# First banks as one accumulation with the weight flag read later, two units by tiles, and a new order of the helpers' work

## Chip, cores and metric

The kernel runs on one core of one Trainium2 chip. The metric is device time of one execution in microseconds (us). Engines are named as in the profile: PE is TensorE (PEld its weight loads), DVE is VectorE, ACT is ScalarE, POOL is GpSimd, SP the queue that issues the DMAs.

## The reference, cut to what matters

Three layers on 4 x 256 tokens of width 256, each with a normalisation ahead of it and a residual sum behind it: a gated feed-forward layer (hidden width 704, integer weights with a zero point and one scale a row), a gated recurrent layer (a scan along the sequence), and the feed-forward layer again, with the same weights.

```python
def _qlinear(x, wq, scale):
    W = (wq.astype(jnp.float32) - ZERO_POINT) * scale[:, None]
    return jnp.einsum('bsd,hd->bsh', x, W)
...
x = x + 0.5 * ffn(layernorm(x))      # qlinear(silu(gate) * up, wq_down, s_down)
x = x + attn(layernorm(x))           # gate, scan, rms-normed g * silu(o), Wo
x = x + 0.5 * ffn(layernorm(x))
```

## The kernel before, in words

**Precision by halves.** Each float32 operand is split into a high part of TensorE's fast float32 kind and a low remainder. `xt_hi`, `xt_lo` are the halves of the normalised, transposed input, `hp` holds both halves of the hidden values, `w_gu`, `w_gu_lo` and `w_dn`, `w_dn_lo` those of the weights. A product is the sum of a high and a low product. A third and a fourth with the weights' low halves are needed only if a weight is too wide for the high part. ScalarE squares the integer weights and sums them (`check_squares`), GpSimd takes the maximum (`check`), and TensorE loads this number into a register (`load_flag`) and branches on it: flag 0 for the first banks, flag 1 for the other gate and up weights, flag 2 for the down weights.

**Tiles.** Tokens are eight tiles of 128, four pairs of 256, two groups of 512. A unit `(f, g, m)` is one of eleven blocks of 128 gate or up rows for group `g` of feed-forward layer `f`; its bank of PSUM holds 512 columns. The banks go round: four of `ring`, and for the first six units two of `pair_ps` as well. Units 0 to 5 of group 0 begin before the whole group is there: `early_high(p, m)` and `early_low(p, m)` are the high and low products of pair `p`, 256 columns, two steps of 128 rows each. Before the change each half bank is an accumulation of its own, and `early_low(1, m)` stands behind flag 0, in a branch whose other side does the units again.

**Helpers.** For each unit pair ScalarE makes a SiLU of the gate (`silu_gate`), VectorE the product with the up half (`h_product`), ScalarE its high part (`h_high`), and VectorE or GpSimd its low part (`h_lo`; the tuple `H_LO_BY_DVE` says which). `silu_gate` and `h_product` give the unit's bank back. `down_begin` and `down_end` are the down products of a pair: the first eight of the 22 steps and the other fourteen. VectorE scales the result (`ffn_evac`), one of VectorE and GpSimd adds it (`add_ffn`), and the next layer's statistics follow: `layer_stats`, `layer_variance`, a power on GpSimd (`layer_rstd`), `layer_shift`, ScalarE's `normalise`, TensorE's `transposes`, ScalarE's `xt_high`, VectorE's `xt_low`. In the recurrent layer `attn_unit(p, j)` are a pair's three inputs, `scan`, `gated_output`, `gated_high` and `gated_lo` make the values of `out_pair`. `scale_w_o` puts the norm's weight into the output weight.

**What sets the order.** Every engine has its queue written out by hand, one call a line, and works through it strictly; semaphores tie the queues together. A call that waits holds all calls behind it on its engine.

Of the kernel before, what the change touches and what calls it, by code (L numbers as in the profile page):

```python
# [67 lines left out]
ATTN_ORDER = ((0, 0), (0, 1), (0, 2), (1, 1), (1, 0), (1, 2), (2, 1), (2, 0), (2, 2), (3, 0), (3, 1), (3, 2))  # L68
# [5 lines left out]
def macaron_kernel(nc, x_in, w_gu_in, w_down_in, scales_in, s_down_in, w_attn_in, out):  # L74
    with ExitStack() as ctx:
# [218 lines left out]
        def _(pool):  # L294
# [104 lines left out]
            h_lo(0, 0, 3)  # L399
            check(2)  # L400
            h_lo(0, 1, 0)
            h_lo(0, 1, 1)
            layer_rstd(1, 0)
            attn_weights_low(1)
            attn_weights_low(2)
            h_lo(0, 1, 2)
            h_lo(0, 1, 3)
            h_lo(0, 1, 4)
            layer_rstd(1, 1)
            layer_rstd(1, 2)  # L410
            sum_of_squares(0)
            add_ffn(0, 3)
            layer_rstd(1, 3)
            gated_lo(0)
# [7 lines left out]
            sum_of_squares(3)  # L422
            out_rms(2)
            out_rms(3)
            layer_rstd(2, 2)
            layer_rstd(2, 3)
            h_lo(1, 0, 0)
            h_lo(1, 0, 1)
            h_lo(1, 0, 2)
            h_lo(1, 0, 3)  # L430
            h_lo(1, 0, 4)
            h_lo(1, 1, 0)
            h_lo(1, 1, 1)
            h_lo(1, 1, 2)
            h_lo(1, 1, 3)
            h_lo(1, 1, 4)
            add_ffn(1, 1)
            add_ffn(1, 2)

        @block.scalar  # L440
        def _(act):
# [127 lines left out]
            cast(0)  # L569
# [13 lines left out]
            silu_gate(0, 0, 2)  # L583
            h_high(0, 0, 0)
            normalise(0, 3)
            silu_gate(0, 0, 3)
            xt_high(0, 2)
            xt_high(0, 3)
            h_high(0, 0, 1)
            silu_gate(0, 0, 4)  # L590
            h_high(0, 0, 2)
            silu_gate(0, 0, 5)
            h_high(0, 0, 3)
            silu_gate(0, 1, 0)
# [5 lines left out]
            attn_weights_high(0)  # L600
            h_high(0, 1, 0)
            silu_gate(0, 1, 2)
            h_high(0, 1, 1)
            attn_weights_high(1)
            attn_weights_high(2)
            silu_gate(0, 1, 3)
            normalise(1, 0)
# [4 lines left out]
            silu_gate(0, 1, 5)  # L612
            h_high(0, 1, 4)
            h_high(0, 1, 5)
            tail_copy(0, 1)
            attn_weights_high(GATES)
            normalise(1, 1)
            silu_of_i(0)
            tanh_of_f(0)
            square_of_g(0)  # L620
            forget_gate(0)
            xt_high(1, 1)
            normalise(1, 2)
            silu_of_i(1)
            silu_of_o(0)
            xt_high(1, 2)
            tanh_of_f(1)
            gated_high(0)
            forget_gate(1)
            square_of_g(1)  # L630
            normalise(1, 3)
            silu_of_o(1)
            xt_high(1, 3)
            silu_of_i(2)
            gated_high(1)
            tanh_of_f(2)
            forget_gate(2)
            square_of_g(2)
            silu_of_o(2)
            normalise(2, 0)  # L640
            tanh_of_f(3)
            forget_gate(3)
            silu_of_i(3)
            gated_high(2)
# [371 lines left out]
        def _(pe):  # L1016
# [255 lines left out]
            with pe.Else():  # L1272
                first_units_again()
# [143 lines left out]
```

## Time and profile before

| | us |
|---|---|
| median of 3 runs (106.81 to 107.77) | 107.57 |
| the profiled execution's own time | 107.38 |
| its span, from the first to the last record | 105.5 |
| TensorE busy in the span | 99.6 (94%) |
| VectorE busy | 81.1 (77%) |
| ScalarE busy | 71.7 (68%) |
| GpSimd busy | 55.1 (52%) |

The rows quoted further down are of the one profiled execution, and their times count from the start of its span. Matmuls overlap one another, so that a stream of them is read by the distance between starts and not by the duration of one. "Idle before" in brackets is the time that an engine stood still ahead of a row, with what released it.

### The profile page before, as it was taken

What the parts mean: (1) busy time and instruction counts of PE and PEld (TensorE: products, weight loads), DVE (VectorE), ACT (ScalarE), POOL (GpSimd) and SP (SyncE); (2) the same over time, 40 slices, a digit from 0 to 9 for tenths busy, and PEclk for the clock granted to TensorE, in tenths of its full rate; (3) what the DMA queues carried; (4) which work ended last, traced back from release to release, by engine and by line L of the source; (5) the groups of instructions that cost most, each with busy time, mean ns of one, the idle gap of its engine ahead of it and who ended that gap; (6) DMA issues with size and microseconds to landing.
All of it is one profiled execution on the core that took longest, in us unless ns stands there. A gap on an engine that the chain in (4) does not pass through costs nothing.

```text
span 105.5 us, 1997 instructions
## 1 busy us (share of the span) xinstructions
PE 99.6 (94%) x656; PEld 89.6 (85%) x656; DVE 81.1 (77%) x185; ACT 71.7 (68%) x131; POOL 55.1 (52%) x62
## 2 busy tenths in 40 slices
PE   6989899999999899999999999999999999999970
PEld 6969778777988699999999999888887888889970
DVE  0599799889999976989788998898766538446651
ACT  5099899999664974957777579842889799067000
POOL 3221986853439994054360925705072976945640
PEclk9999999999999999999999999999999999999999
DMA  2999950000000000000000000000000000000155
GB/s 76 270 353 380 370 237 12 0 6 0 3 3 6 0 0 0 6 0 0 0 0 6 0 0 3 0 6 0 3 0 0 6 0 0 0 6 0 49 172 182
DMA packets 3517, 5.69 MB, mean 54 GB/s; under 512 B 432, under 2 KB 2608, under 8 KB 3376
## 3 DMA queue, kind: packets, MB, share of 16 engines
q1 hardware_dynamic: 3504, 5.51, 15.2%
q8 instruction: 9, 0.15, 0.5%
q14 instruction: 4, 0.03, 0.1%
HBM read 4.46 MB, written 1.05 MB: 52 GB/s over the span
## 4 chain that ended last, share of the span: by engine, by line
PE 68%; ACT 9%; DVE 6%; DMA 5%; issue 4%; SPq 3%; POOL 2%; DVEq 0%; ACTq 0%
PE ring L1062 17%; PE pair_ps L1155 14%; PE ring L1100 12%; PE ring L1106 12%; PE pair_ps L1062 7%; DMA w_gu_raw<-w_gu_in 5%; PE xt_ps L1040 5%; ACT hp L507 2%; ACT silu_g L498 2%; ACT xn L475 2%; POOL rstd L354 1%; SPq L268 1%; PE xt_ps L1155 1%; DVE w_o L791 1%; ACT squares L457 1%
## 5 line engine op out<-in xcount | busy, mean ns | idle before, releaser
L361 POOL TENSOR_TENSOR hp<-h,hp 128x512 fp32r<-128x512 f32 x18 | 25.1, 1408 | 14.0 <-ACT hp L507 14.0
L1106 PE MATMUL ring<-xt_lo,w_gu 128*128 128x512 f32 x76 | 24.3, 401 | 0.0
L1100 PE MATMUL ring<-xt_hi,w_gu 128*128 128x512 f32 x76 | 23.8, 394 | 0.1
L1155 PEld LDWEIGHTS pair_ps<-w_dn,hp 128*128 128x128 f32 x165 | 21.0, 191 | 1.3 <-issue 0.8
L1155 PE MATMUL pair_ps<-w_dn,hp 128*128 128x256 f32 x165 | 21.9, 285 | 0.2 <-ACT hp L517 0.2
L749 DVE SCALAR_TENSOR_TENSOR h<-ring,scales,silu_g 128x512 f32<-128x512 f32 (+1 forms) x23 | 17.0, 748 | 5.9 <-ACT silu_g L498 3.9
L498 ACT ACTIVATE silu_g<-ring,scales 128x512 f32<-128x512 f32 (+1 forms) x23 | 15.7, 685 | 6.8 <-PE ring L1106 6.7
L354 POOL TENSOR_TENSOR rstd<-var_eps,neg_half 128x2 f32<-128x2 f32 x12 | 9.0, 750 | 16.8 <-DVE var_eps L702 16.6
L1100 PEld LDWEIGHTS ring<-xt_hi,w_gu 128*128 128x128 f32 x76 | 14.0, 188 | 3.4 <-issue 0.5
L1106 PEld LDWEIGHTS ring<-xt_lo,w_gu 128*128 128x128 f32 x76 | 13.2, 189 | 2.8 <-issue 0.7
L475 ACT ACTIVATE xn<-x,shift,rstd 128x256 f32<-128x256 f32 x20 | 10.9, 595 | 5.5 <-DVE shift L729 5.4
L1062 PE MATMUL ring<-xt_hi,w_at_hi 128*128 128x256 f32 x48 | 14.0, 292 | 0.0
L1062 PE MATMUL ring<-xt_hi,w_at_lo 128*128 128x256 f32 x48 | 13.6, 282 | 0.0
L1062 PE MATMUL ring<-xt_lo,w_at_hi 128*128 128x256 f32 x48 | 13.6, 282 | 0.0
L507 ACT CAST hp<-h 128x512 fp32r<-128x512 f32 x20 | 12.0, 616 | 2.0 <-DVE h L749 1.9
L695 DVE BATCH_NORM_STATS2 stats<-x 128x6 f32<-128x256 f32 x24 | 9.1, 417 | 2.5 <-DMA x<-x_in 2.0
L1062 PEld LDWEIGHTS ring<-xt_hi,w_at_hi 128*128 128x128 f32 x48 | 9.2, 191 | 0.4 <-issue 0.2
L1062 PEld LDWEIGHTS ring<-xt_lo,w_at_hi 128*128 128x128 f32 x48 | 9.2, 191 | 0.0
L1062 PEld LDWEIGHTS ring<-xt_hi,w_at_lo 128*128 128x128 f32 x48 | 9.2, 191 | 0.0
L736 DVE TENSOR_TENSOR xt_lo<-xt_ps,xt_hi 128x512 fp32r<-128x512 f32 x11 | 7.4, 683 | 1.5 <-ACT xt_hi L482 1.5
L482 ACT CAST xt_hi<-xt_ps 128x512 fp32r<-128x512 f32 x11 | 6.4, 582 | 2.0 <-PE xt_ps L1040 1.9
L1040 PE MATMUL xt_ps<-ident,xn 128*128 128x128 f32 x44 | 6.7, 276 | 0.4 <-ACT xn L475 0.4
(86 smaller groups left out, 162.9 us busy)
## 6 DMA issues: line engine op xcount, KB each, us to landing
w_gu_raw<-w_gu_in SPq DMA_DIRECT2D x4, 256.0 KB, 4.1
w_at_raw<-w_attn_in SPq DMA_DIRECT2D x1, 1024.0 KB, 10.3
x<-x_in SPq DMA_DIRECT2D x3, 256.0 KB, 4.1
w_dn_raw<-w_down_in SPq DMA_DIRECT2D x1, 768.0 KB, 7.3
out<-x SPq DMA_DIRECT2D x3, 256.0 KB, 2.3
w_gu_raw<-w_gu_in SPq DMA_DIRECT2D x1, 384.0 KB, 5.5
x<-x_in SPq DMA_DIRECT2D x2, 128.0 KB, 2.1
out<-x SPq DMA_DIRECT2D x2, 128.0 KB, 2.2
```

The source lines that it names most:

```text
L354: pool.tensor_tensor(rstd[:, pair_tiles(p)], var_eps[:, pair_tiles(p)], neg_half[:, :], ALU.pow).then_inc(rstd_ready, 1)
L361: pool.tensor_tensor(hp[:, FULL + c, cols], h32[:, n % SLOTS, :], hp[:, c, cols].bitcast(F32), ALU.subtract).then_inc(h_lo_by_pool, 1)
L475: last = act.activation(xn[:, t, :], x[:, t, :], ACT.Identity, bias=shift[:, t:t + 1], scale=rstd[:, t:t + 1])
L498: act.activation(silu_g[rows(c), n % SLOTS, :], row(bank(u))[src, :], ACT.Silu, scale=scales[src, c:c + 1]).then_inc(silu_ready, 1)
L507: act.copy(hp[:, c, cols], h32[:, n % SLOTS, :]).then_inc(h_hi_ready, 1)
L695: dve.bn_stats(stats[:, t, :], x[:, t, :]).then_inc(stats_done, 1)
L749: dve.scalar_tensor_tensor(out=h32[r, n % SLOTS, :], in0=row(bank(u))[r, :], scalar=scales[r, HC + c:HC + c + 1], in1=silu_g[r, n % SLOTS, :],
L1040: last = pe.transpose(xt_ps[p % 2][:, k, t * P:(t + 1) * P], xn[:, 2 * p + t, k * P:(k + 1) * P], ident[:, :])
L1062: last = pe.matmul(ps, w, v, start=(j == 0), stop=(j == len(parts) - 1))
L1100: pe.matmul(row(bank((f, g, m))), w_gu[:, m, k, :], xt_hi[:, k, cols], start=(k == 0), stop=False)
L1106: last = pe.matmul(row(bank((f, g, m))), w_gu[:, m, k, :], xt_lo[:, k, cols], start=False, stop=(k == KD - 1))
L1155: last = pe.matmul(ps, hp[:, part, cols], w_dn[:, c, :], start=(part == 0), stop=(part == HPARTS - 1))
```

## The change

It has four parts.

- The first banks become one accumulation each: only the first product of a bank starts it and only the last closes it. The low products of pair 1 stand ahead of flag 0, all but each unit's last step (`early_end`). Behind the flag come the products with the weights' low halves, where these are needed (`rest_of_early`), and the six last steps. The branch that did the six units again is gone.
- The high products of pair 0 with units 0 and 1 are done tile by tile, 128 columns at a time (`early_high_tile`), each tile's waiting for its own high half.
- Work changes its engine: `cast(0)` from ScalarE to GpSimd, `cast(2)` from VectorE to ScalarE, `cast(4)` from GpSimd to ScalarE, eight more of the 24 `h_lo` to VectorE (fourteen for six), `add_ffn` of pairs (0, 3), (1, 1) and (1, 2) to VectorE and of (0, 1) to GpSimd, `attn_weights_low(GATES)` to GpSimd, `sum_of_squares(1)` to GpSimd and `sum_of_squares(3)` to VectorE.
- The queues of all five engines but SP are written in another order; `ATTN_ORDER` has units (1, 0) and (1, 1) changed about.

```diff
-ADD_BY_DVE = ((0, 0), (0, 1), (0, 2), (1, 0))
-H_LO_BY_DVE = (2, 4, 5, 11, 17, 23)
+ADD_BY_DVE = ((0, 0), (0, 2), (0, 3), (1, 0), (1, 1), (1, 2))
+H_LO_BY_DVE = (1, 3, 5, 8, 9, 10, 11, 13, 15, 17, 19, 20, 22, 23)
-AT_LO_BY_DVE = (0, 3)
+AT_LO_BY_DVE = (0,)
```

GpSimd's queue:

```diff
             layer_rstd(0, 0)
+            cast(0)
             layer_rstd(0, 1)
+            check(0)
             cast(3)
-            check(0)
             layer_rstd(0, 2)
-            cast(4)
             check(1)
             layer_rstd(0, 3)
+            cast_down(0)
             cast_down(1)
             h_lo(0, 0, 0)
-            cast_down(0)
-            h_lo(0, 0, 1)
-            h_lo(0, 0, 3)
+            h_lo(0, 0, 2)
+            h_lo(0, 0, 4)
             check(2)
+            attn_weights_low(1)
+            attn_weights_low(2)
+            layer_rstd(1, 0)
```

ScalarE's queue:

```diff
-            cast(0)
+            check_squares(0)
             xt_high_first(0)
             xt_high_first(1)
             cast(1)
-            check_squares(0)
             check_squares(1)
+            cast(2)
             check_squares(2)
             xt_high(0, 1)
             check_squares(3)
             check_squares(4)
+            cast(4)
             normalise(0, 2)
             silu_gate(0, 0, 0)
             silu_gate(0, 0, 1)
...
+            h_high(0, 0, 4)
             check_squares(len(PIECES))
...
             check_squares(len(PIECES) + 1)
-            h_high(0, 0, 4)
             h_high(0, 0, 5)
-            silu_gate(0, 1, 1)
             tail_copy(0, 0)
```

VectorE's queue:

```diff
             low(4)
-            low(2)
-            h_product(0, 0, 2)
+            scale_w_o()
+            xt_low(0, 2)
             h_product(0, 0, 3)
-            xt_low(0, 2)
             xt_low(0, 3)
+            h_lo(0, 0, 1)
             h_product(0, 0, 4)
-            h_lo(0, 0, 2)
             h_product(0, 0, 5)
+            h_lo(0, 0, 3)
             h_product(0, 1, 0)
             low_down(0)
-            h_lo(0, 0, 4)
             h_lo(0, 0, 5)
             low_down(1)
             attn_weights_low(0)
-            scale_w_o()
             h_product(0, 1, 1)
             ffn_evac(0, 0)
```

TensorE's functions and queue:

```diff
+            def early_step(part, p, m, k):
+
+                first = part is xt_hi and (p, k) == (0, 0)
+                return pe.matmul(bank((0, 0, m))[:, p, :], w_gu[:, m, k, :], part[:, k, pair_cols(p)], start=first,
+                                 stop=(part is xt_lo and (p, k) == (1, KD - 1)))
...
+            def early_high_tile(t, m):
+
+                if m == 0:
+                    pe.wait_ge((first_hi, xt_hi_ready)[t], 1)
+                if t == 0 and m in piece_at:
+                    pe.wait_ge(gu_cast[piece_at.index(m)], 1)
+                cols = slice(t * P, (t + 1) * P)
+                for k in range(KD):
+                    pe.matmul(bank((0, 0, m))[:, 0, cols], w_gu[:, m, k, :], xt_hi[:, k, cols], start=((t, k) == (0, 0)),
+                              stop=False)
...
+            def early_end(m):
+                early_step(xt_lo, 1, m, KD - 1).then_inc(unit_done, 1)
+
+            def rest_of_early(wide_weights):
+
+                with pe.If(wide_weights >= EXACT_BITS):
+                    for m in range(EARLY):
+                        weight_rest(0, 0, m)
...
-            early_high(0, 0)
-            early_high(0, 1)
+            early_high_tile(0, 0)
+            early_high_tile(1, 0)
+            early_high_tile(0, 1)
+            early_high_tile(1, 1)
             early_high(0, 2)
...
+            early_low(1, 4)
+            early_low(1, 5)
             head_bits = load_flag(0)
-            with pe.If(head_bits < EXACT_BITS):
-                early_low(1, 0)
...
-            with pe.Else():
-                first_units_again()
-
+            rest_of_early(head_bits)
+            early_end(0)
...
+            early_end(5)
+            transposes(0, 2)
             gate_up_high(0, 0, 6)
-            transposes(0, 2)
             gu_bits = load_flag(1)
             gate_up_low(0, 0, 6, gu_bits)
```

## Rows read from the trace of the kernel before

**Rows 1.** Busy time by stretch: length, then each engine, granted clock, DMA share, GB/s

```profile
5.50:14.10 8.60, 7.67 (x58) 7.00 (x58) 7.71 (x28) 8.00 (x19) 4.67 (x8) 1.00 1.02 370
14.10:24.20 10.10, 10.07 (x46) 7.90 (x47) 9.38 (x16) 9.93 (x19) 7.00 (x6) 1.00 0.08 31
24.20:34.80 10.60, 9.99 (x64) 8.45 (x62) 10.17 (x20) 7.17 (x14) 5.82 (x6) 1.00 0.01 3
34.80:102.40 67.60, 67.47 (x468) 62.00 (x468) 51.25 (x117) 45.06 (x80) 36.08 (x34) 1.00 0.03 9
```

**Rows 2.** Timeline of TensorE: start, busy time, line, operation, idle time before

```profile
6.89 1.22 PE L1068 MATMUL ring<-xt_hi,w_gu 128*128 128x256 f32 x8 [0.28 <-issue]
...
11.27 0.64 PE L1068 MATMUL pair_ps<-xt_hi,w_gu 128*128 128x256 f32 x4
12.29 1.22 PE L1068 MATMUL ring<-xt_lo,w_gu 128*128 128x256 f32 x8 [0.38 <-issue]
...
14.13 0.70 PE L1100 MATMUL ring<-xt_hi,w_gu 128*128 128x512 f32 x2
14.67 0.60 PE L1040 MATMUL xt_ps<-ident,xn 128*128 128x128 f32 x4
15.23 0.73 PE L1106 MATMUL ring<-xt_lo,w_gu 128*128 128x512 f32 x2
...
26.44 2.07 PE L1155 MATMUL pair_ps<-w_dn,hp 128*128 128x256 f32 x14 [0.19 <-ACT hp L517]
...
33.73 0.63 PE L1106 MATMUL ring<-xt_lo,w_gu 128*128 128x512 f32 x2
34.78 0.66 PE L1040 MATMUL xt_ps<-ident,xn 128*128 128x128 f32 x4 [0.42 <-ACT xn L475]
...
59.20 0.28 PE L1062 MATMUL ring<-xt_hi,w_at_lo 128*128 128x256 f32 x1
59.53 0.48 PE L1062 MATMUL pair_ps<-w_at_hi,hp 128*128 128x256 f32 x2
```

**Rows 3.** Chain of work that ended last: start, its share of the chain, what

```profile
12.32 1.01 ACT xn L475 x2
13.33 0.67 ACT silu_g L498
...
27.60 0.97 DVE w_o L791
...
35.44 0.46 PE ring L1100 x2
...
37.29 2.95 PE ring L1062 x24
```

**Rows 4.** Timeline of ScalarE

```profile
5.43 0.63 ACT L463 ACTIVATE w_gu<-w_gu_raw 128x512 fp32r<-128x512 int32 x1 [3.21 <-DMA w_gu_raw<-w_gu_in]
...
6.69 0.64 ACT L463 ACTIVATE w_gu<-w_gu_raw 128x512 fp32r<-128x512 int32 x1
7.22 0.71 ACT L457 ACTIVATE squares<-w_gu_raw,neg_zero_point 128x512 bf16<-128x512 int32 x1
...
11.47 0.72 ACT L457 ACTIVATE squares<-w_gu_raw,neg_zero_point 128x512 bf16<-128x512 int32 x1 [0.37 <-DMA w_gu_raw<-w_gu_in]
...
25.68 0.62 ACT L517 CAST hp<-h 64x512 fp32r<-64x512 f32 x1
```

**Rows 5.** Loads of the flag by TensorE's sequencer (count, ns min/median/max, starts), and its reduction

```profile
L1239 PEldq TENSOR_LOAD <-max_sq x3: 306/311/493, 11.3 to 24.7; - x3
...
23.86 0.84 POOL L342 CROSS_LANE_REDUCE max_sq<-sum_sq 128x1 f32<-128x2 f32 x1 [0.21 <-ACT squares L457]
```

**Rows 6.** Operations of one line: count, ns min/median/max, first and last start

```profile
L361 POOL TENSOR_TENSOR hp<-h,hp x18: 1287/1296/1977, 16.6 to 95.7; 128x512 fp32r<-128x512 f32 x18
...
L759 DVE TENSOR_TENSOR hp<-h,tail_hi x4: 690/991/1604, 25.1 to 96.5; 64x512 fp32r<-64x512 f32 x4
...
L791 DVE TENSOR_SCALAR w_o<-w_at_raw,scales x2: 339/872/1405, 27.6 to 28.9; 128x256 f32<-128x256 f32 x2
```

More of the change, by code:

```diff
@@ L581, in _ @@
             silu_gate(0, 0, 1)
[L582 to L594 removed]
+            silu_gate(0, 0, 2)
+            xt_high(0, 2)
+            silu_gate(0, 0, 3)
+            normalise(0, 3)
+            h_high(0, 0, 0)
+            h_high(0, 0, 1)
+            xt_high(0, 3)
+            h_high(0, 0, 2)
+            silu_gate(0, 0, 4)
+            h_high(0, 0, 3)
+            silu_gate(0, 0, 5)
+            silu_gate(0, 1, 0)
+            h_high(0, 0, 4)
+            check_squares(len(PIECES))
             check_squares(len(PIECES) + 1)
[L596 removed]
             h_high(0, 0, 5)
[L598 removed]
             tail_copy(0, 0)
             attn_weights_high(0)
+            attn_weights_high(1)
+            silu_gate(0, 1, 1)
+            silu_gate(0, 1, 2)
             h_high(0, 1, 0)
[L602 removed]
             h_high(0, 1, 1)
[L604 removed]
             attn_weights_high(2)
             silu_gate(0, 1, 3)
+            attn_weights_high(GATES)
             normalise(1, 0)
@@ L894, in _ @@
             normalise(0, 1)
-            cast(2)
             layer_stats(0, 2)
+            low(1)
             layer_variance(0, 2)
@@ L928, in _ @@
             layer_variance(1, 0)
+            layer_shift(1, 0)
             h_product(0, 1, 2)
-            layer_shift(1, 0)
             h_product(0, 1, 3)
             ffn_evac(0, 1)
-            add_ffn(0, 1)
+            h_lo(0, 1, 2)
             xt_low(1, 0)
@@ L936, in _ @@
             layer_stats(1, 1)
+            layer_variance(1, 1)
+            h_lo(0, 1, 3)
             h_product(0, 1, 5)
+            h_lo(0, 1, 4)
+            layer_shift(1, 1)
             h_lo(0, 1, 5)
-            layer_variance(1, 1)
-            layer_shift(1, 1)
-            attn_weights_low(GATES)
+            gate_input(0)
+            scan(0)
             ffn_evac(0, 2)
@@ L958, in _ @@
             scan(1)
-            sum_of_squares(1)
             attn_evac(0)
             gated_output(1)
-            xt_low(1, 3)
             layer_stats(2, 0)
@@ L979, in _ @@
             attn_evac(2)
+            sum_of_squares(3)
             gated_output(3)
+            h_product(1, 0, 0)
             layer_stats(2, 2)
-            h_product(1, 0, 0)
             gated_lo(3)
@@ L996, in _ @@
             h_product(1, 0, 4)
+            h_lo(1, 0, 1)
             h_product(1, 0, 5)
+            h_lo(1, 0, 3)
             h_product(1, 1, 0)
+            h_lo(1, 0, 5)
             h_product(1, 1, 1)
             h_product(1, 1, 2)
-            h_lo(1, 0, 5)
+            h_lo(1, 1, 1)
+            h_lo(1, 1, 2)
             h_product(1, 1, 3)
+            h_product(1, 1, 4)
             ffn_evac(1, 0)
-            h_product(1, 1, 4)
             h_product(1, 1, 5)
+            h_lo(1, 1, 4)
             h_lo(1, 1, 5)
+            add_ffn(1, 0)
             ffn_evac(1, 1)
-            add_ffn(1, 0)
+            add_ffn(1, 1)
             ffn_evac(1, 2)
+            add_ffn(1, 2)
             last_evac(0)
@@ L1063, in product @@
                 return last
+            def early_step(part, p, m, k):
+                first = part is xt_hi and (p, k) == (0, 0)
+                return pe.matmul(bank((0, 0, m))[:, p, :], w_gu[:, m, k, :], part[:, k, pair_cols(p)], start=first,
+                                 stop=(part is xt_lo and (p, k) == (1, KD - 1)))
             def early(part, p, m):
                 for k in range(KD):
-                    last = pe.matmul(bank((0, 0, m))[:, p, :], w_gu[:, m, k, :], part[:, k, pair_cols(p)],
-                                     start=(part is xt_hi and k == 0), stop=(part is xt_lo and k == KD - 1))
-                return last
+                    early_step(part, p, m, k)
             def early_high(p, m):
@@ L1087, in early_low @@
                     pe.wait_ge(xt_lo_ready, p + 1)
-                last = early(xt_lo, p, m)
-                if p == 1:
-                    last.then_inc(unit_done, 1)
+                if p == 0:
+                    early(xt_lo, p, m)
+                else:
+                    early_step(xt_lo, p, m, 0)
+            def early_end(m):
[4 more added lines that the diff above has]
+                        weight_rest(0, 0, m)
             def gate_up_high(f, g, m):
@@ L1307, in _ @@
             attn_unit(0, 1)
-            down(0, 2, dn_bits)
+            down_begin(0, 2)
             attn_unit(0, 2)
+            down_end(0, 2, dn_bits)
             down_begin(0, 3)
```

163 lines of the change are left out of this document (72 added, 91 removed).

## The prediction

> **What bounds the kernel now.** I began with the table by stage [rows 1]: its first number is the length of a stretch, its second TensorE's busy time. From 34.80 us on TensorE is busy 67.47 of 67.60 us, at a granted clock of 1.00 in every stretch, so there the kernel is its matmuls, and no other engine's speed matters unless it makes TensorE wait. Idle time lies in front: 0.93 us up to 14.10 and 0.61 us between 24.20 and 34.80. VectorE is then nearly as full as TensorE (9.38 of 10.10 and 10.17 of 10.60), and ScalarE has 9.93 of 10.10 in the second stretch: the helpers, each in order, decide when TensorE may go on.
>
> Next I read TensorE's own rows for the places where it stands [rows 2]. A 256-column product takes 0.12 us in a stream (24 in 2.95) and a 512-column one 0.23 (two in 0.46) [rows 3]. So I count: 11.27 plus four products is 11.75, the next start is 12.29: 0.54 us, the first flag and its branch. 14.13 follows twelve products from 12.29, 1.44 us, after 0.40. The transposes at 14.67 last to about 15.0 and the next product starts at 15.23: 0.2, the second flag. At 26.44 `down_end(0, 0)` starts some 0.35 late, on a copy of ScalarE. 33.73 plus 0.46 is 34.19, but the transposes of pair (1, 0) start at 34.78: 0.59. The out product of pair 1 starts at 59.53, where 59.20 plus 0.12 gives 59.32: 0.21. All that can be won by order alone is some 2.2 us.
>
> Last the chain of waits [rows 3], to see what stands behind these places. Up to 14.13 it isn't the flag: it is ScalarE's `normalise(0, 2)` at 12.32 and `silu_gate(0, 0, 0)` at 13.33, which frees a bank for unit 6. Ahead of 34.78 it runs through `scale_w_o` on VectorE at 27.60.
>
> **The change part by part.** The profiled execution took 107.38 us, of which the span is 105.5; the median of the three timed runs is 107.57, 0.19 above it. I sum against 107.38 and add that 0.19.
>
> *Tiles.* Four 256-column products become eight of 128 columns. Four transposes of 128 columns are busy 0.60 us and four products of 256 columns 0.64 [rows 2], so a narrow product may cost as much as a wide one, 0.12, or at best half, 0.06: between 0 and 0.48 more. I take 0.09 each, near the transposes' pace without the last one's drain, 0.24 more in all. In return the first two may start when the first tile's high half is there. ScalarE now does `check_squares(0)` ahead of it instead of a cast that took 0.63 [rows 4]; a check of that size has a period of about 0.71, so the two halves come at 6.51 and 6.84 where the second came by 6.79 (TensorE started at 6.89). Two narrow products run at 6.6, six from 6.94, and unit 2 can start at 7.48. But unit 2 waits for `cast(1)` anyway, which started at 6.69 and took 0.64. Result: 0 within 0.1. `cast(0)` goes to GpSimd, where at ScalarE's price it ends at 6.1, between two powers, the second of which starts at 7.0 as before; `cast(2)` goes from VectorE to ScalarE and would end at 8.6, ahead of unit 4 at 9.0. Both are covered by 0.4 us or more; uncovered they would cost what they are late.
>
> *Flag later.* The rest of the first banks' low products, all but one step a unit, now stands ahead of the flag: six products, 0.72 us, cover 0.54 of waiting. TensorE would be through them at 12.45, with the flag checked long before. How far its sequencer reads ahead is shown from one side: the third flag's load was at 24.7 [rows 5], 1.7 us ahead of the product behind it at 26.44. If it reads ahead like that, there is no gap and the six last steps end at 13.2; if not, a gap of 0.5, and 13.7. Neither is paid for, because what comes then is late: see the next part.
>
> *ScalarE in front.* `cast(4)` moves from GpSimd to ScalarE and stands between `check_squares(4)`, which starts when its DMA lands at 11.47 and takes 0.72, and `normalise(0, 2)`. A cast of this size takes 0.63 [rows 4]. So normalising starts at 12.75 instead of 12.32, its two rows take 1.0, `silu_gate(0, 0, 0)` starts at 13.75 and ends 14.42; unit 6 starts at 14.55, 0.42 late. The transposes of pair (0, 2) now go ahead of unit 6, in time that is idle, but then only unit 6's two products, 0.46 us, cover the second flag, which costs about 1.0 from its dispatch (14.13 to 15.23 before). The next products start at 15.5 to 15.6 against 15.23. I take 0.3 late, between 0 and 0.5.
>
> *VectorE, 15 to 24 us.* The two `h_lo` that it did here become two others, so its load is equal, but `scale_w_o` now stands ahead of the last two `xt_low`, with them and three `h_product` queued behind it. If its two halves take 0.4 each, the second `xt_low` ends at 20.5 and TensorE needs it at 20.7. One half took 0.34, the other 1.41 [rows 6]. With the long one `(0, 1, 0)`'s low products wait until 21.4. I take the short one, because GpSimd's next subtraction waits for a ScalarE copy at 18.4. So `down_begin(0, 0)` stays 0.3 late.
>
> *Third flag.* ScalarE runs both checks of the down weights back to back and by my counting on from 18.4 ends them at about 24.95, then one `h_high` and the tail copy (0.62 each [rows 4]), done at 26.2. GpSimd's reduction took 0.84 [rows 5]; behind it the flag needs 0.9, so `down_end(0, 0)` may start at 26.3 to 26.8, against 26.44. I take 26.80: **+0.36**, in which the earlier 0.3 is contained.
>
> *Pair (1, 0).* `scale_w_o`, 1.7 us in its two halves [rows 6], no longer stands between `down_end(0, 0)` and the layer's statistics. By the same counting the pair is evacuated at 28.75; GpSimd has `attn_weights_low(2)` ahead of the power, which returns some 0.35, and `xn` is there at about 33.9. TensorE arrives at 34.19 + 0.36. The gap of 0.59 goes: **-0.59**, and 0 if the chain is a further 0.6 late.
>
> *Attention and the end.* The product at 59.53 waits for the low half of pair 1's gated output. What feeds it comes earlier: `add_ffn(0, 3)` goes to VectorE, where such an operation of two SBUF inputs has 0.69 as its free price against 1.29 on GpSimd [rows 6], and `attn_weights_low(GATES)` and `sum_of_squares(1)` leave VectorE. I take the gap as gone, **-0.21**, and 0 at worst. Past it the order stays dense by the stage table. At the end `add_ffn(1, 2)` comes to VectorE, ahead of `last_evac(0)`: 0.69 us that fit into the 1.3 us of one tile's eleven products. Nothing gained or lost, between -0.2 and +0.2.
>
> Sum: 0.36 - 0.59 - 0.21 = -0.44 us. 107.38 becomes 106.94, and the median 107.1.
>
> **Rivals.** *VectorE and GpSimd hold each other.* The longest of each kind tells it: a `tail` subtraction of VectorE took 0.69 to 1.60 us, a subtraction of GpSimd 1.29 to 1.98, with inputs in SBUF on both [rows 6]. The change takes eight `h_lo` from GpSimd, but sets fourteen on VectorE, where each can stand behind one of GpSimd's. In the first half there are seven, where four stood. If all seven are stretched by 0.5 to 0.9, as the long row is, VectorE owes 3.5 to 6 us between 20 and 42 us; its idle time from 14.10 to 34.80 is 1.15 us, and TensorE's 0.59 and 0.21 can absorb another 0.8. TensorE is late by 1.6 or more: 109.2. It decides from about 3.0 us of stretching, which is +1.08. Against it: GpSimd has fewer of them too, ten instead of eighteen.
>
> The Trainium skill bears on this rival: "GPSIMD Engine Reference", section 1 (Specifications), says that GpSimd's SBUF interfaces are shared with VectorE, with contention where VectorE's instruction has two SBUF inputs. The rows quoted for this rival agree in direction. Should every such pair collide, the rule gives that rival's 109.2; should they rarely meet, my 107.1.
>
> *The front comes out clean.* If the checks end early enough, all the gaps from 14 us on close: 0.2 at the second flag, 0.35 at 26.44, 0.59 and 0.21, together -1.35: 106.2. For it speaks that ScalarE's two checks move behind the `h_high` that TensorE needs. Against it the row of the last DMA at 11.47, behind which ScalarE has a cast more.
>
> *The change does nothing it says for the time.* The flag's gap only moves, from 12.29 to about 12.5. As unit 6 is later still, this leaves 107.1 as it is, and would show only in the rows. It is counted with the forecast.
>
> **How the numbers follow.** Within about 1%, 1.08 us, a measurement of this kernel can't be told from no change; the three runs alone spread by 0.96. My forecast, 107.1, with its own ends 106.6 (the third flag in time) and 107.9 (the long `scale_w_o`, 0.7 to 0.8 late), has 0.50; a clean front 0.30; the two engines holding each other 0.20. So faster 0.30, same 0.50, slower 0.20. The range from 105.9 to 108.7 takes in the clean front with 0.3 for the end and the earliest flag, and the lower part of the slow case up to the point where 0.1 is left out on each side.
>
> **What would show it.** Right: the first wide product of unit 6 starts after 14.3 behind a SiLU of ScalarE; no idle time at 34.2 to 34.8 or ahead of the out product of pair 1; no wait of TensorE from 35 to 102 over 0.1 us. Wrong to the good: unit 6 before 14.1 and `down_end(0, 0)` without idle time. Wrong to the bad: VectorE subtractions over 1.2 us, and TensorE waiting for `xt_lo` or `h_lo` from 20 to 42 us.

## The result, and the profile after

Four runs of the changed kernel have a median of 108.39 us (108.23 to 108.64), four of the kernel before 107.53: the ratio is 1.0097, with a 95% interval from 1.0059 to 1.0135. The change costs 0.9 us, where 0.44 less was forecast. The profiled span grew from 105.5 to 106.3 us. One execution of experiment 14 below, 110.19 us at a granted clock of 0.984, is left out of its ratio.

First the table by stretch, for the same four stretches as in [rows 1]; after the length the second number is TensorE's busy time.

```profile
5.50:14.10 8.60, 8.20 (x64) 7.74 (x65) 8.24 (x27) 8.19 (x19) 4.06 (x7) 1.00 1.01 350
14.10:24.20 10.10, 9.28 (x42) 6.61 (x40) 10.04 (x17) 9.66 (x19) 5.88 (x6) 1.00 0.12 49
24.20:34.80 10.60, 9.71 (x63) 8.75 (x62) 9.58 (x17) 7.33 (x14) 5.33 (x6) 1.00 0.01 2
34.80:102.40 67.60, 67.12 (x470) 61.67 (x469) 58.55 (x126) 45.48 (x81) 25.25 (x26) 1.00 0.03 9
```

Idle time of TensorE is length less busy time. Against [rows 1] it fell by 0.53 us in the first stretch, and rose by 0.79, 0.28 and 0.35 in the others: +0.89 in all, about the measured loss. The granted clock is 1.00, the upper level of 2.4 GHz, in every stretch, so it isn't the clock. Next the places, in TensorE's timeline (start, busy time, line, operation; in brackets the idle time before and its releaser).

```profile
6.86 1.16 PE L1094 MATMUL ring<-xt_hi,w_gu 128*128 128x128 f32 x8 [0.23 <-ACT xt_hi L478]
...
13.89 0.60 PE L1040 MATMUL xt_ps<-ident,xn 128*128 128x128 f32 x4
14.38 0.70 PE L1125 MATMUL ring<-xt_hi,w_gu 128*128 128x512 f32 x2
15.34 0.73 PE L1131 MATMUL ring<-xt_lo,w_gu 128*128 128x512 f32 x2 [0.25 <-issue]
...
22.70 0.70 PE L1125 MATMUL ring<-xt_hi,w_gu 128*128 128x512 f32 x2 [0.57 <-DVE h L741]
...
25.21 1.18 PE L1166 MATMUL pair_ps<-w_dn,hp 128*128 128x256 f32 x8 [0.89 <-POOL hp L361]
...
27.62 0.62 PE L1125 MATMUL ring<-xt_hi,w_gu 128*128 128x512 f32 x2
28.07 1.84 PE L1166 MATMUL pair_ps<-w_dn,hp 128*128 128x256 f32 x14
...
35.16 0.63 PE L1131 MATMUL ring<-xt_lo,w_gu 128*128 128x512 f32 x2
35.76 0.66 PE L1040 MATMUL xt_ps<-ident,xn 128*128 128x128 f32 x4
...
59.93 0.28 PE L1062 MATMUL ring<-xt_hi,w_at_lo 128*128 128x256 f32 x1
60.05 0.40 PE L1062 MATMUL pair_ps<-w_at_hi,hp 128*128 128x256 f32 x2
...
85.14 0.71 PE L1125 MATMUL ring<-xt_hi,w_gu 128*128 128x512 f32 x2 [0.48 <-DVE h L741]
```

Of the gaps of [rows 2] only the second flag's is left (0.25 at 15.34). There is none ahead of the last steps of the first banks, none at `down_end(0, 0)` (28.07 follows 27.62 in the usual 0.45), none ahead of the transposes at 35.76 nor ahead of the out product at 60.05. Three new ones stand in their place: 0.57, 0.89 and 0.48, together 1.94 us. The chain of waits (start, share, what) runs through VectorE just before each:

```profile
20.09 1.79 DVE hp L751
21.89 0.68 DVE h L741
...
23.28 1.30 POOL hp L361
...
82.46 1.65 DVE hp L751
84.23 0.77 DVE h L741
```

L751 is VectorE's `h_lo`, L361 GpSimd's, L741 `h_product`. Here are VectorE's rows:

```profile
20.09 1.79 DVE L751 TENSOR_TENSOR hp<-h,hp 128x512 fp32r<-128x512 f32 x1
21.81 1.53 DVE L741 SCALAR_TENSOR_TENSOR h<-ring,scales,silu_g 128x512 f32<-128x512 f32 x2
23.37 1.74 DVE L751 TENSOR_TENSOR hp<-h,hp 128x512 fp32r<-128x512 f32 x1
...
27.52 0.96 DVE L774 SCALAR_TENSOR_TENSOR w_dn_lo<-w_dn_raw,w_dn 128x768 fp32r<-128x768 int32 x1
28.39 1.79 DVE L790 TENSOR_TENSOR w_at_lo<-w_at_raw,w_at_hi 128x512 fp32r<-128x512 f32 x1
...
82.38 1.72 DVE L751 TENSOR_TENSOR hp<-h,hp 128x512 fp32r<-128x512 f32 x1
84.23 0.76 DVE L741 SCALAR_TENSOR_TENSOR h<-ring,scales,silu_g 64x512 f32<-64x512 f32 x1
```

and GpSimd's:

```profile
20.05 1.29 POOL L361 TENSOR_TENSOR hp<-h,hp 128x512 fp32r<-128x512 f32 x1 [0.39 <-ACT hp L498]
23.28 1.29 POOL L361 TENSOR_TENSOR hp<-h,hp 128x512 fp32r<-128x512 f32 x1 [1.94 <-ACT hp L498]
...
27.59 2.04 POOL L349 TENSOR_TENSOR w_at_lo<-w_at_raw,w_at_hi 128x512 fp32r<-128x512 f32 x1 [2.14 <-ACT w_at_hi L519]
...
82.26 1.30 POOL L361 TENSOR_TENSOR hp<-h,hp 128x512 fp32r<-128x512 f32 x1 [4.39 <-ACT hp L498]
```

Lay them side by side. At 20.05, 23.28 and 82.26 GpSimd starts (with `h_lo(0,0,2)`, `h_lo(0,0,4)` and one of the second layer), and VectorE 0.04 to 0.12 us later. GpSimd takes its free 1.29 or 1.30; VectorE ends 0.54 after GpSimd each time (21.88 and 21.34, 25.11 and 24.57, 84.10 and 83.56), where alone it takes 0.68. At 27.52 it is the other way about: VectorE started first, and GpSimd takes 2.04 instead of 1.29 and ends 1.15 after VectorE (29.63 and 28.48). So the two don't share evenly: the first goes at its own pace, and the second still has all but 0.14 of its free time ahead of it when the first ends (0.54 of 0.68, 1.15 of 1.29). On VectorE `h_product` is queued behind the held subtraction, and `h_product` gives TensorE its bank back: that is the wait at 22.70 and the one at 85.14. The one at 25.21 is put down to GpSimd, which had been done at 24.57; the subtraction that really came last is VectorE's `h_lo(0,0,3)`, ended at 25.11: `down_begin` needs the low halves 0 to 3, and GpSimd's at 23.28 is number 4.

The Trainium skill says the same of who stands: by "SBUF — State Buffer", section "SBUF: two separate sides", the pair of ports is an exclusive lock, and of a GpSimd operation that reads SBUF and a VectorE operation with two SBUF inputs the one that starts first has it for its whole instruction. The trace agrees as to who waits for whom; its rest of 0.54 is a little under the free 0.68.

### The profile page after: what moved, and what is told of

It is laid out like the page before. It is cut to its first block, busy times and chain, and to the rows that moved or that the text cites. A ratio compares the mean times of both kernels' runs of the same rounds, so it can differ in the third digit from the quotient of the medians.

```text
span 106.3 us, 2004 instructions
## 1 busy us (share of the span) xinstructions
PE 99.5 (94%) x660; PEld 89.6 (84%) x660; DVE 89.6 (84%) x193; ACT 72.1 (68%) x132; POOL 42.1 (40%) x53
## 3 DMA queue, kind: packets, MB, share of 16 engines
q1 hardware_dynamic: 3504, 5.51, 15.6%
## 4 chain that ended last, share of the span: by engine, by line
PE 79%; DVE 9%; DMA 3%; ACT 2%; issue 2%; POOL 1%; SPq 1%; DVEq 0%; ACTq 0%
PE pair_ps L1166 19%; PE ring L1062 17%; PE ring L1131 13%; PE ring L1125 12%; PE pair_ps L1062 7%; PE xt_ps L1040 4%; PE ring L1068 3%; DMA w_gu_raw<-w_gu_in 3%; DVE hp L751 3%; DVE h L741 3%; PE pair_ps L1068 2%; PE xt_ps L1166 1%; POOL hp L361 1%; PE ring L1094 1%; DVE xt_lo L728 1%
## 5 line engine op out<-in xcount | busy, mean ns | idle before, releaser
L361 POOL TENSOR_TENSOR hp<-h,hp 128x512 fp32r<-128x512 f32 x10 | 12.9, 1296 | 15.5 <-ACT hp L498 15.5
L741 DVE SCALAR_TENSOR_TENSOR h<-ring,scales,silu_g 128x512 f32<-128x512 f32 (+1 forms) x23 | 17.0, 748 | 2.2 <-ACT silu_g L489 1.8
L489 ACT ACTIVATE silu_g<-ring,scales 128x512 f32<-128x512 f32 (+1 forms) x23 | 15.6, 686 | 3.5 <-PE ring L1131 3.4
L751 DVE TENSOR_TENSOR hp<-h,hp 128x512 fp32r<-128x512 f32 x10 | 10.4, 1048 | 1.5 <-ACT hp L498 1.3
```

What stands on the lines that cost most here:

```text
L361: pool.tensor_tensor(hp[:, FULL + c, cols], h32[:, n % SLOTS, :], hp[:, c, cols].bitcast(F32), ALU.subtract).then_inc(h_lo_by_pool, 1)
L489: act.activation(silu_g[rows(c), n % SLOTS, :], row(bank(u))[src, :], ACT.Silu, scale=scales[src, c:c + 1]).then_inc(silu_ready, 1)
L741: dve.scalar_tensor_tensor(out=h32[r, n % SLOTS, :], in0=row(bank(u))[r, :], scalar=scales[r, HC + c:HC + c + 1], in1=silu_g[r, n % SLOTS, :],
L751: dve.tensor_tensor(lo, h32[r, n % SLOTS, :], hi.bitcast(F32), ALU.subtract).then_inc(h_lo_by_dve, 1)
```

## Experiments

All fifteen ran against the kernel before, in five rounds each; its median was 107.39, 107.33, 107.41 and 107.61 in the four groups, so the ratios are the better measure across groups. My theory was the holding just read; the rivals were VectorE's mere load, and the front (flag, transposes, `cast(4)`).

**1. The early pair back on GpSimd.**

```diff
-H_LO_BY_DVE = (1, 3, 5, 8, 9, 10, 11, 13, 15, 17, 19, 20, 22, 23)
+H_LO_BY_DVE = (5, 8, 9, 10, 11, 13, 15, 17, 19, 20, 22, 23)
```

(and the two calls moved from VectorE's queue to GpSimd's)

> The changed kernel with two subtractions, h_lo(0,0,1) and h_lo(0,0,3), given back to GpSimd, in its queue between (0,0,0), (0,0,2) and (0,0,4). Theory (VectorE's subtraction stands until GpSimd's is over): the two VectorE rows of 1.79 and 1.74 us are gone, down_begin(0,0) starts at 23.4 to 24.0 instead of 25.21, TensorE's 0.57 ahead of 22.70 and 0.89 ahead of 25.21 go; the time falls by 0.7 to 1.2, to about 107.4. Rival (the front is late by ScalarE's cast, and whoever subtracts later is late): down_begin stays at 24.8 or later, because GpSimd now has four subtractions of 1.3 us in a row from 18.4, and the time stays within 0.3 of 108.4.

Measured: 106.82 (ratio 0.9948, 0.9927 to 0.9968), 1.57 less than the changed kernel and more than I had expected. The waits at 22.70 and 25.21 are gone, `down_begin(0, 0)` starts at 23.29. Two subtractions of fourteen turn the loss into a gain.

**2. All six early ones on VectorE.**

```diff
-H_LO_BY_DVE = (1, 3, 5, 8, 9, 10, 11, 13, 15, 17, 19, 20, 22, 23)
+H_LO_BY_DVE = (0, 1, 2, 3, 4, 5, 8, 9, 10, 11, 13, 15, 17, 19, 20, 22, 23)
```

> The changed kernel with all six subtractions of the first group, (0,0,0) to (0,0,5), on VectorE, so that GpSimd has none from 18 to 25 us. Theory: each of them takes 0.69, though VectorE has three more: 4.1 us for six instead of 4.2 for three; down_begin(0,0) starts at about 24.4 instead of 25.21 and the time falls by 0.3 to 0.9. Rival (VectorE is simply overloaded in this stretch): three more operations make it later, down_begin at 27 or so, the time above 109.

Measured: 108.08 (1.0072, 1.0046 to 1.0097). With three more subtractions on VectorE than the change has, and none on GpSimd, it is 0.3 faster than the changed kernel, which the two intervals don't separate, and 1.3 slower than experiment 1. Each takes its free time, as its VectorE rows show:

```profile
19.76 1.28 DVE L748 TENSOR_TENSOR hp<-h,hp 128x512 fp32r<-128x512 f32 x2
...
21.62 0.68 DVE L748 TENSOR_TENSOR hp<-h,hp 128x512 fp32r<-128x512 f32 x1
```

So VectorE's load has a price as well: TensorE still waits 0.22 at 23.24 for an `h_product` that stands behind subtractions, though these meet nothing. The 0.89 ahead of `down_begin` is gone (it starts at 23.91), and the late wait stays (0.49 at 84.42).

**3. The late pair back on GpSimd.**

```diff
             h_product(1, 0, 4)
-            h_lo(1, 0, 1)
             h_product(1, 0, 5)
-            h_lo(1, 0, 3)
```

(and both calls in GpSimd's queue)

> The changed kernel with h_lo(1,0,1) and h_lo(1,0,3) of the second feed-forward layer given back to GpSimd. Theory: the VectorE row of 1.72 us at 82.38 is gone, h_product(1,0,4) is not held, TensorE's 0.48 ahead of 85.14 goes, the time falls by 0.4 to 0.6 to about 107.9. Rival (TensorE waits there because ScalarE's SiLU at 80.98 is late): the wait stays and so does the time.

Measured: 107.57 (1.0027, 1.0011 to 1.0043), 0.82 less than the changed kernel. No wait from 79 to 87; 0.56 and 0.89 stay at the early place.

**4. The front alone, on the kernel before.** One accumulation a bank, flag later, transposes of (0, 2) ahead of unit 6, and the change's order of the first banks' products (not shown); no tiles, nothing else.

```diff
+            early_low(1, 5)
             head_bits = load_flag(0)
-            with pe.If(head_bits < EXACT_BITS):
...
+            rest_of_early(head_bits)
+            early_end(0)
...
+            transposes(0, 2)
             gate_up_high(0, 0, 6)
-            transposes(0, 2)
```

> The kernel before with TensorE's front alone: one accumulation for a bank, low products ahead of the flag, the six last steps behind it, the transposes of pair (0,2) ahead of unit 6; no tiles, all other queues as before. Theory: the flag's wait of 0.54 goes and nothing follows from it, unit 6 still starts at 14.1 behind ScalarE; the time is that of before within 0.3. Rival (the flag was worth its 0.54): faster by 0.4 to 0.6.

Measured: 106.70 (0.9946, 0.9927 to 0.9966). This seemed to say that my zero for the flag was wrong. Experiments 7, 8 and 12 say otherwise.

**5. Both pairs back.** The edits of 1 and 3.

> The changed kernel with two early subtractions, h_lo(0,0,1) and (0,0,3), and two late ones, h_lo(1,0,1) and (1,0,3), back on GpSimd: the edits of the first and the third experiment together. Alone they brought 1.57 and 0.82 us. If the two places of holding are two separate delays of one dense stream: 106.0 to 106.3 us, no wait of TensorE over 0.1 us between 20 and 26 nor between 78 and 86, and the best kernel so far. Rival, the delays overlap (a later part of the order gives a delay back, so that only the larger counts): 106.7 to 106.9 us, as with the early pair alone.

Measured: 106.31 (0.9895, 0.9871 to 0.9920). TensorE's rows have no idle time from 15.6 on, and `down_begin`, `down_end` and the transposes of (1, 0) follow what is ahead of them:

```profile
23.75 1.21 PE L1166 MATMUL pair_ps<-w_dn,hp 128*128 128x256 f32 x8
...
26.19 0.61 PE L1125 MATMUL ring<-xt_hi,w_gu 128*128 128x512 f32 x2
26.74 2.10 PE L1166 MATMUL pair_ps<-w_dn,hp 128*128 128x256 f32 x14
```

So without four subtractions the change is 1.0 us faster than the kernel before, and these four cost 2.1 us (1.0097 to 0.9895).

**6. No tiles.** The changed kernel with `early_high(0, 0)` and `early_high(0, 1)` instead of the four `early_high_tile`:

```diff
-            early_high_tile(0, 0)
-            early_high_tile(1, 0)
-            early_high_tile(0, 1)
-            early_high_tile(1, 1)
+            early_high(0, 0)
+            early_high(0, 1)
```

> The changed kernel with units 0 and 1 again multiplied with the whole first pair, 256 columns at once, all else as changed. Prediction's term, 0 within 0.1: 108.3 to 108.5 us. Rival A, a narrow product costs as much as a wide one and nothing hides it: 107.9 us. Rival B, the first products start 0.2 to 0.3 us sooner by the tiles and that is kept: 108.6 to 108.7 us. In the trace, the four tile products' starts and the start of unit 2 tell the price of a narrow product.

Measured: 108.40 (1.0107, 1.0076 to 1.0139), against 1.0097 with tiles. The tiles are worth nothing. In the changed kernel's rows the narrow products of 7.40 to 7.74 start 0.11 to 0.12 us apart, like wide ones, where the prediction took 0.09.

**7. The later flag alone, on the kernel before.** Experiment 4 with the transposes left as before, behind unit 6's high products.

> The kernel before with the one accumulation and the later flag alone: no tiles, the transposes of pair (0, 2) behind unit 6's high products as they were, all queues of the other engines as before. Theory, it is the flag: 106.7 to 106.9 us as in the fourth experiment, unit 6 again ahead of 14.0, no idle time of 0.5 ahead of the last steps. Rival, it was the transposes ahead of unit 6, which the fourth experiment also had: 107.3 to 107.5 us, no change against before. The prediction's valuation of the flag, nothing, is the rival's number.

Measured: 107.29 (0.9991, 0.9972 to 1.0009): nothing. The theory that the flag alone makes experiment 4's gain fell. The half microsecond has moved behind the last steps, where unit 6 waits for its bank and starts at 14.17, against 14.13 in [rows 2]:

```profile
14.17 0.70 PE L1125 MATMUL ring<-xt_hi,w_gu 128*128 128x512 f32 x2 [0.33 <-ACT silu_g L498]
```

**8. The transposes ahead of unit 6 alone, on the kernel before.**

```diff
+            transposes(0, 2)
             gate_up_high(0, 0, 6)
-            transposes(0, 2)
```

> The kernel before with one line moved: the transposes of pair (0, 2) go ahead of unit 6's high products; the flag and all else as before. It is the other half of the fourth experiment, which had this and the later flag and came to 106.70 us, where the flag alone came to 107.29. Theory, the two only work together (with the old flag the next products cannot start before 15.2 to 15.3, because unit 6's products alone cover the second flag): 107.2 to 107.5 us, a wait of about 0.3 on issue ahead of unit 6's low products. Rival, the earlier transposes are the whole of the gain: 106.7 to 106.9 us.

Measured: 107.11 (0.9983, 0.9956 to 1.0009): nothing that can be told, with 0.21 on issue ahead of unit 6's low products. The two alone give 0.1% and 0.2%, together 0.5%: the interval of the sum reaches that of experiment 4, so whether the two help each other by 0.3 us stays open.

**9. Same engines, other order.** On the changed kernel, VectorE's queue only:

```diff
-            h_lo(0, 0, 1)
             h_product(0, 0, 4)
+            h_lo(0, 0, 1)
             h_product(0, 0, 5)
...
             layer_variance(2, 3)
+            h_lo(1, 0, 1)
             layer_shift(2, 3)
...
             h_product(1, 0, 4)
-            h_lo(1, 0, 1)
             h_product(1, 0, 5)
```

> The changed kernel with every operation on the engine the change gave it; only VectorE's order differs: h_lo(0,0,1) goes behind h_product(0,0,4), and h_lo(1,0,1) moves up to between layer_variance(2,3) and layer_shift(2,3), where VectorE stood idle for 0.81 us. Theory, what costs is an h_product that has to wait behind a subtraction which stands beside one of GpSimd's: h_product(0,0,4) then runs at about 20.6 instead of 21.9, h_lo(0,0,1) starts as GpSimd's ends (21.34) and takes 0.7, and h_lo(0,0,3) falls into GpSimd's pause from 21.34 to 23.28; the waits of 0.57, 0.89 and 0.48 go: 106.4 to 107.0 us. Rival, VectorE just has more work than it can do there, wherever it stands: 108.2 to 108.5 us, waits as they were.

Measured: 106.71 (0.9946, 0.9923 to 0.9969), 1.68 less than the changed kernel with not one operation on another engine. This is the run that decides against mere load as the cause. VectorE's rows, free times again at the early place, and the late place missed:

```profile
20.39 0.75 DVE L741 SCALAR_TENSOR_TENSOR h<-ring,scales,silu_g 128x512 f32<-128x512 f32 x1 [0.42 <-ACT silu_g L489]
21.06 0.68 DVE L751 TENSOR_TENSOR hp<-h,hp 128x512 fp32r<-128x512 f32 x1
...
82.52 1.75 DVE L751 TENSOR_TENSOR hp<-h,hp 128x512 fp32r<-128x512 f32 x1
```

At 82.52 the other late subtraction, `h_lo(1,0,3)`, now meets the one that GpSimd starts at 82.42 and takes 1.75; TensorE waits 0.41 at 85.20. My expectation had that wait gone: moving one only let the next one meet. At the early place one meeting is turned round and not avoided: VectorE's `h_lo(0,0,3)` starts first, at 22.66, and GpSimd's, from 22.88, takes 1.63, for which TensorE doesn't wait.

**10. The early split alone, on the kernel before.** GpSimd 0, 2, 4 and VectorE 1, 3, 5 of (0, 0), at the change's places.

```diff
+            h_lo(0, 0, 1)
             h_product(0, 0, 4)
-            h_lo(0, 0, 2)
             h_product(0, 0, 5)
+            h_lo(0, 0, 3)
             h_product(0, 1, 0)
             low_down(0)
-            h_lo(0, 0, 4)
```

> The kernel before with the early subtractions split as the change splits them: GpSimd 0, 2 and 4, VectorE 1, 3 and 5 of (0, 0), at the places in the queues that the change gives them, all else as before. By the rows of before h_lo(0,0,1) would start on VectorE at about 20.1, and GpSimd's h_lo(0,0,2) waits for a copy of ScalarE that ends at 20.9: they do not meet, nor do the next two. Theory, only a meeting costs: 107.2 to 107.5 us, the three of VectorE at 0.7 us each. Rival, it is the split that costs (GpSimd gives down_begin(0, 0) its last low half later, VectorE has a subtraction ahead of h_product(0,0,4)): 107.9 to 108.4 us.

Measured: 107.82 (1.0045, 1.0019 to 1.0071), below the rival and above the theory. They don't meet, as expected, and `down_begin(0, 0)` is in time; but a third thing happens, seen in TensorE's rows:

```profile
23.96 1.11 PE L1155 MATMUL pair_ps<-w_dn,hp 128*128 128x256 f32 x8
...
27.28 2.06 PE L1155 MATMUL pair_ps<-w_dn,hp 128*128 128x256 f32 x14 [1.27 <-POOL max_sq L342]
```

GpSimd's `h_lo(0,0,4)` now stands ahead of `check(2)`. It starts at 24.16, behind its copy on ScalarE, and takes 1.58, as VectorE's `low_down(0)` had started at 23.64; so the check starts at 25.71, where before it stood at 23.86 [rows 5], and the third flag comes late. The time is up by only 0.5, since the gap of 0.59 ahead of the transposes of (1, 0) [rows 2] takes part of it back: it is not there any more.

**11. The late pair alone, on the kernel before.**

```diff
             h_product(1, 0, 4)
+            h_lo(1, 0, 1)
             h_product(1, 0, 5)
+            h_lo(1, 0, 3)
```

> The kernel before with the late pair alone: h_lo(1,0,1) and h_lo(1,0,3) go from GpSimd to VectorE, at the places of the change. TensorE waited for nothing there, and VectorE had 0.92 and 0.59 us idle. Theory, they meet: GpSimd's h_lo(1,0,2) starts at about 81.75, VectorE's h_lo(1,0,1) at 82.05 ends 0.54 after it (1.5 us long), h_product(1,1,0) comes about 1.1 us late and TensorE waits 0.3 to 0.6 near 85: 107.7 to 107.9 us, the mirror of the third experiment. Rival, VectorE's idle time takes it: 107.2 to 107.5 us.

Measured: 107.85 (1.0047, 1.0015 to 1.0079), the loss of experiment 3 the other way round. VectorE's row, beside a GpSimd subtraction from 81.44 to 82.75, and TensorE's:

```profile
81.62 1.67 DVE L757 TENSOR_TENSOR hp<-h,hp 128x512 fp32r<-128x512 f32 x1
```

```profile
84.33 0.70 PE L1100 MATMUL ring<-xt_hi,w_gu 128*128 128x512 f32 x2 [0.38 <-DVE h L747]
```

Again 0.54 after GpSimd's end (83.29 and 82.75), in a kernel that has nothing else of the change.

**12. Experiment 5 with the front of before.** No tiles, flag 0 ahead of the low products of pair 1, transposes behind unit 6.

> The fifth experiment's kernel (106.31 us, no wait of TensorE after 15.6) with TensorE's front of the kernel before: no tiles, an accumulation for each half bank, the low products of pair 1 behind flag 0, the transposes of pair (0, 2) behind unit 6. It takes the named part of the change out where nothing later can hide what that part brings. Theory, the flag costs nothing because unit 6 waits for its bank anyway: 106.1 to 106.5 us. Rival, the flag's 0.5 us was only covered by later waits and now shows: 106.7 to 107.0 us.

Measured: 106.35 (0.9906, 0.9872 to 0.9940) against 0.9895: the part that gives the change its name is worth nothing here. TensorE's rows show unit 6 waiting for ScalarE:

```profile
13.63 0.64 PE L1068 MATMUL pair_ps<-xt_lo,w_gu 128*128 128x256 f32 x4
14.83 0.70 PE L1100 MATMUL ring<-xt_hi,w_gu 128*128 128x512 f32 x2 [0.57 <-ACT silu_g L493]
```

The old flag's own gap doesn't show in this profile: TensorE had waited 0.61 for a weight cast of ScalarE ahead of 8.32 and came to the flag later than in [rows 2]. With the new front (experiment 5) unit 6 starts at 14.64 without a wait, behind the transposes.

**13. Experiment 5 with `cast(4)` back on GpSimd**, between `layer_rstd(0, 2)` and `check(1)`.

```diff
             layer_rstd(0, 2)
+            cast(4)
             check(1)
...
             check_squares(4)
-            cast(4)
             normalise(0, 2)
```

> The fifth experiment's kernel (106.31 us) with cast(4) back on GpSimd, between layer_rstd(0, 2) and check(1), new front. Theory one, the cast on ScalarE is what makes the first SiLU and unit 6 late: normalise(0, 2) starts 0.5 sooner, unit 6 at about 14.1, 105.8 to 106.0 us. Theory two, with the new front TensorE's own stream and the last steps bound unit 6 (they end at 13.9 to 14.1 with the transposes half a microsecond more), and the SiLU waits for them: 106.2 to 106.5 us.

Measured: 106.02 (0.9850, 0.9826 to 0.9874) against 0.9895 for experiment 5: 0.3 us by the medians, 0.5 by the ratios. ScalarE's row shows what bounds now:

```profile
13.56 1.27 ACT L494 ACTIVATE silu_g<-ring,scales 128x512 f32<-128x512 f32 x2 [0.19 <-PE ring L1068]
```

The first SiLU waits for TensorE's last steps, as theory two had it, but the time, 106.02, is next to theory one's 105.8 to 106.0.

**14. Experiment 12 with the same cast back.**

> The twelfth experiment's kernel (old front, 106.35 us) with cast(4) back on GpSimd. There unit 6 waited 0.57 for a SiLU of ScalarE. Theory, the cast is what that SiLU was late by: the wait goes down to 0.1 or nothing, 105.8 to 106.1 us, and then the old front is as good as or better than the new one. Rival, the SiLU is late by the last DMA and its check, not by the cast, or the flag's check comes later and its gap returns: 106.2 to 106.5 us.

Measured: 105.94 (0.9856, 0.9831 to 0.9880), as good as 13. These two are the fastest of the study, 1.5% below the kernel before, the one with the new front and the other with the old. The wait at unit 6 went only from 0.57 to 0.48, but unit 6 starts at 14.07: the SiLU now comes behind a `normalise(0, 2)` that waits 0.47 for VectorE's `layer_shift(0, 2)`. So the time came as the theory said, by another row than it named.

**15. Unit 7's high products ahead of flag 1**, in experiment 5's kernel.

```diff
             gate_up_high(0, 0, 6)
+            gate_up_high(0, 0, 7)
             gu_bits = load_flag(1)
             gate_up_low(0, 0, 6, gu_bits)
-            gate_up(0, 0, 7, gu_bits)
+            gate_up_low(0, 0, 7, gu_bits)
```

> The fifth experiment's kernel with unit 7's two high products moved ahead of the load of flag 1. They take 0.46 us, which covers the 0.25 us on issue ahead of unit 6's low products (15.59 in that profile). Theory, this gap is paid for, since TensorE waits for nothing behind it: 105.9 to 106.1 us, no idle time at 15 to 16. Rival, unit 7's bank is not free that early (its SiLU of a unit two back ends at about 14.9) and the gap becomes a wait for ScalarE, or helpers limit what follows: 106.2 to 106.4 us.

Measured: 107.62 (1.0000, 0.9975 to 1.0025), by the ratios 1.1 us worse than experiment 5 and worse than the rival. The profiled execution, at 108.39 us, is one of the two slowest of twelve. TensorE's rows, then ScalarE's:

```profile
14.61 1.53 PE L1125 MATMUL ring<-xt_hi,w_gu 128*128 128x512 f32 x4
16.39 1.20 PE L1131 MATMUL ring<-xt_lo,w_gu 128*128 128x512 f32 x4 [0.25 <-issue]
```

```profile
17.16 0.69 ACT L493 ACTIVATE silu_g<-ring,scales 128x512 f32<-128x512 f32 x1 [1.07 <-PE ring L1131]
```

The gap of 0.25 is the same as without the edit: the load of the flag moved along with the products ahead of it and was not covered by them. Unit 7's products start at 15.44 and not at 15.07, because their bank is free only when VectorE's `h_product` ends at 15.30. Unit 6 is closed 0.8 later, ScalarE stands 1.07 for it, and all helpers behind are late: 0.47 on issue at `down_end(0, 0)` and 0.32 ahead of the transposes of (1, 0).

## Why the prediction was wrong

**The step that failed** is "VectorE, 15 to 24 us": "The two `h_lo` that it did here become two others, so its load is equal", from which followed "So `down_begin(0, 0)` stays 0.3 late". The load was equal, the moment wasn't. The change starts `h_lo(0,0,1)` and `h_lo(0,0,3)` within 0.1 us of GpSimd's `h_lo(0,0,2)` and `h_lo(0,0,4)`; both are held (1.79 and 1.74 us), and TensorE waits 0.57 and 0.89. Experiment 1 takes that away, experiment 9 takes it away without changing who does what. That step also passed over a move in TensorE's own queue: the change puts `down_begin(0, 0)` one unit sooner, behind the high products of unit (0, 1, 3) instead of (0, 1, 4), so that it wants its low halves 0.92 us sooner. Without the holding it starts at 23.75 (experiment 5), 0.45 sooner than before and not 0.3 later. What this adds to the 0.89 no run separates.

**The second miss** is "Past it the order stays dense by the stage table". The late pair has the same meeting at 82.26 and costs 0.48 in the rows, 0.8 in time (experiment 3), 0.4 to 0.5 set alone on the kernel before (experiment 11).

**The rival that came true** is "VectorE and GpSimd hold each other". Its direction held, its price of 1.6 did not as I worked it out: I had VectorE owe a sum and let it decide "from about 3.0 us of stretching". The ten whole-tile subtractions of VectorE took 10.4 us in the changed kernel by the page's groups, 3.6 over ten times 0.68, but what counts is where they stood: three long ones cost 1.94 of waits. The sign I had named for it, VectorE subtractions over 1.2 us and TensorE waiting for `h_lo`, was there. The held `w_at_lo` at 28.39, 1.79 long, is followed by no wait of TensorE.

**The clean front** came near in its number at the same time, which my chances didn't allow for: without the four subtractions the kernel takes 106.31, where that rival gave 106.2. Not all its parts came: the second flag keeps its 0.25, and the next products start at 15.59 against 15.23. The profile of experiment 5 is ahead of the one before by 0.23 at the transposes of (1, 0) (34.55 and 34.78), by 0.92 at the last out product of the recurrent layer (72.02 and 72.94) and by 1.13 at TensorE's last product. So the two rivals were no alternatives but terms of one sum: about -1.1 for the new order without the holding, and +2.1 for the holding.

**Terms that held.** The tiles are 0 (experiment 6). The later flag by itself is paid nothing (experiments 7 and 12); in 7 what comes behind it is late. ScalarE's `cast(4)` in front was put at 0.3 (experiments 13 and 14: 0.3 to 0.5); unit 6 started at 14.38 where 14.55 was worked out, the next products at 15.34 where 15.5 to 15.6 was. `scale_w_o` was short (two halves in 0.61 at 17.64). The gap ahead of pair (1, 0) and that ahead of the out product of pair 1 closed, in experiment 5 too.

**Terms mis-sized.** The third flag was put at +0.36, with `down_end(0, 0)` at 26.80. In experiment 5, without the holding, it starts at 26.74, but that agreement is luck: it follows in 0.55, with no wait for the flag, so the 0.35 that stood at 26.44 is gained and the lateness comes from the front (15.59 against 15.23). In the changed kernel itself that can't be seen, as `down_begin` is late by more. The attention was put at -0.21, and experiment 5 gained some 0.7 between the transposes of (1, 0) and the last out product.

**What stays open** is why experiment 4 gained 0.5% when its two halves gave 0.1 and 0.2. From unit 6 to TensorE's last product the profiles of before and of experiments 4, 7 and 8 all take 88.0 to 88.2 us, so it lies ahead of unit 6, which starts at 14.13, 13.92, 14.17 and 13.77. Nor did a run split the 1.0 us that experiment 5 gains: experiment 12 takes the front out of it and 13 and 14 `cast(4)`, but the other moves between engines and the new orders were not tried singly.

## What to carry to other kernels

When a subtraction or product of two SBUF operands moves between VectorE and GpSimd, don't only add up loads: write the two engines' start times beside each other, and where they fall together count the second one from the end of the first. For the float32 128x512 operations here VectorE's ended 0.54 or 0.55 us after GpSimd's, and GpSimd's 1.15 or 1.16 after VectorE's. Then look at what is queued behind the held operation; if it frees a bank or feeds the bounding engine, put that ahead of it, which here brought 1.7 us with no operation on another engine (experiment 9), against 2.1 for giving four subtractions back (experiment 5). And two rivals of opposite sign can both be true, so ask of each pair whether they exclude each other before giving them chances.

## What the runs showed that I had not expected

- VectorE's held subtraction ended 0.54 or 0.55 after GpSimd's in all six meetings read here (three `h_lo` and the `w_at_lo` at 28.39 in the changed kernel, one each in experiments 9 and 11), whichever kernel it was. GpSimd's is held in the same way: in the kernel before a GpSimd subtraction at 30.64, 0.10 behind a VectorE addition of 0.69, took 1.75.
- Five subtractions of (0, 0) on GpSimd from 18.18 on span 7.03 us in experiment 1, the last of them held to 2.03 by a VectorE operation that started 0.12 sooner, and that is faster for the kernel than three and three that meet.
- Work put ahead of a flag's load doesn't cover the load if that work itself has to wait: in experiment 15 two more products, which waited for VectorE until 15.30, left the gap at 0.25.
- Not every VectorE operation is held: beside the five subtractions of GpSimd in experiment 5 (18.62 to 25.66) `xt_lo` at 19.71, with one input in PSUM and one in SBUF, took 0.69 and the two `h_product` at 22.04 together 1.54, as when alone.
